# A two-layer token tower: the second layer rebuilt around slots of two heads on array tiles

## Chip, cores and metric

The kernel runs on one core of a Trainium2 chip. The metric is the time of one execution on the device in microseconds (us). Three runs of the kernel before gave 8785.19, 8802.37 and 8821.44 us; the median is 8802.37 us.

## What is computed

The input is 16 sequences of 512 token ids. A first layer embeds them and runs a recurrent and windowed attention block and an expert block with gathers; it isn't touched here. The second layer takes the hidden rows h (16 x 512 x 128, float32) and adds two blocks to them. Both work on a layer norm of h:

```python
# attention: 8 heads of 64, full softmax over 512 keys
xn  = rms_norm(layernorm(h), gamma)
q,k,v = split(xn @ w_qkv)                      # 8 heads x 64 each
q,k = q*cos + rot(q)*sin, k*cos + rot(k)*sin   # rot: (x0,x1) -> (-x1,x0)
h   = h + softmax(q @ k.T / 8) @ v @ w_out
# top-16 attention: 8 heads of 16
x   = layernorm(h);  x = x + conv3(x) + pos_b
q,k,v = split(x @ qkv_w.T + qkv_b)             # 8 heads x 16 each
# for every query only the 16 largest of 512 logits take part in the softmax
h   = h + softmax_top16(q @ k.T * 128**-0.5) @ v @ wo_w.T + wo_b
```

For each sequence both blocks have 8 heads x 4 chunks of 128 queries = 32 score tiles of 128 x 512. Below, "a" is the first block and "f" is the second.

## The kernel before

The program is `layer0` and then `layer1`, with the hidden rows passed through DRAM. All of the change is in `layer1` (and in how `kernel` lays out its weights). Each engine has its own instruction list, written out by hand, and they meet at counting semaphores; each engine works strictly in the order of its list.

**The walk.** `rounds` runs one round for each sequence, with two rounds at each end written out and the rest in a loop of two rounds. A round is a `walk` of 32 steps (`UNITS`). In a step every engine does its tasks for one a unit and one f unit; a unit is one head of one chunk, chunks outermost. The f units come 42 steps behind (`UNITS + F_LAG`), since the second block needs the whole first block of its sequence. So the f branch goes on for 42 steps after the last a unit.

**One unit.** TensorE makes scores (`a_s` L1398, `f_sc` L1453) into one of three shared PSUM banks `SC`. For a, VectorE takes the row maximum (`a_m` L1661) and ScalarE the exponential with its sum (`a_e` L1531). For f, VectorE finds the 8 largest (`f_max1` L1667), strikes them out into `f_s` (`f_strike1` L1672), does it again (`f_max2` L1679, L1680), and multiplies the mask with ScalarE's exponential (`f_mask` L1689; exponential L1547). TensorE transposes the four 128 x 128 blocks of the probabilities (`turn` L1421) into `AT` or `FT`, ScalarE copies them out (`a_ev` L1537, `f_ev` L1553), and TensorE multiplies with the values (`a_v` L1407: 4 products, 64 columns; `f_v` L1464: 4 products, 17 columns). In float32 every product is two weight loads and two matmul records in the trace. The heads are separated by zeros: each head's keys lie in their own 128-row tile `k_t[h]`, `k_f[h]` of which the other heads' rows are zero, so every score product fills all 128 rows.

**Between the units** (`"piece"`). Everything else goes through one PSUM bank `R`, one user after the other. For the next sequence's a: norm, a sum of squares on ScalarE, a second norm, the transpose `turn_a` (L1344), sixteen projections `project` (L1354: q, swapped q, k, swapped k for each of 4 head pairs, from weights stored twice), each multiplied with its table by VectorE (`rotate` L1631) and added by GpSimd (L1318, L1323), and four value projections (L1363, copies L1510). For f: norm, `turn_f` (L1372), convolution on VectorE (L1647 to L1650), q and k (L1377, L1381), eight masked copies of k on ScalarE (`f_k` L1525), and values (L1386). After every 8 units the chunk's end runs: divide by the sum, transpose, output projection, residual, all in `AT` or `FT` (a: L1436, L1443; f: L1474, L1479; VectorE L1697, L1704, L1711, L1719). GpSimd adds the bias to the residual once for each sequence (L1309).

Before the first round `layer1` runs all pieces of sequence 0 back to back.

## Time and profile before

| | |
|---|---|
| median of the runs | 8802.37 us (8785.19 to 8821.44) |
| span of the profiled execution | 8782.5 us |
| layer 2 in it: last store of layer 1 to the end | 5516.6 to 8782.5 us |
| TensorE, matmul / weight load | 7318.8 us (83%) / 6312.4 us (72%) |
| VectorE | 6654.6 us (76%) |
| ScalarE | 3807.2 us (43%) |
| GpSimd | 4344.1 us (49%), nearly all of it gathers of layer 1 |

The profile records one execution from its first to its last instruction; no device time was given for that execution alone. Its span lies 2.7 us under the fastest of the three runs and 19.9 us under their median, so differences of the span are carried over to the median as they are. Records of matmuls overlap: the time that one takes from the engine is the distance between the starts of two neighbours, not its duration. The granted clock of TensorE is given as a share of 2.4 GHz; 0.50 means 1.2 GHz.

### The profile page before, as it was taken

What the parts mean: (1) busy time and instruction counts of PE and PEld (TensorE: products, weight loads), DVE (VectorE), ACT (ScalarE), POOL (GpSimd) and SP (SyncE); (2) the same over time, 40 slices, a digit from 0 to 9 for tenths busy, and PEclk for the clock granted to TensorE, in tenths of its full rate; (3) what the DMA queues carried; (4) which work ended last, traced back from release to release, by engine and by line L of the source; (5) the groups of instructions that cost most, each with busy time, mean ns of one, the idle gap of its engine ahead of it and who ended that gap; (6) DMA issues with size and microseconds to landing.
All of it is one profiled execution on the core that took longest, in us unless ns stands there. A gap on an engine that the chain in (4) does not pass through costs nothing. (4 is left out here: it accounts for less than half of the span.)

```text
span 8782.5 us, 150117 instructions
## 1 busy us (share of the span) xinstructions
PE 7318.8 (83%) x43392; PEld 6312.4 (72%) x43392; DVE 6654.6 (76%) x30393; ACT 3807.2 (43%) x11122; POOL 4344.1 (49%) x4445
## 2 busy tenths in 40 slices
PE   7888888788878878878778784689999999889997
PEld 7787787777777777777777774366666666666675
DVE  5777777777777777777777775377788878878888
ACT  3444444444444444444444442244444444444443
POOL 2777777777777777777777777200000000000000
PEclk7676776777777777777777776799999999999998
DMA  2333333333333333333333333000000000000000
GB/s 63 103 103 104 103 104 104 101 104 102 103 103 103 104 102 103 104 102 103 104 103 104 103 102 103 26 3 3 5 3 4 3 4 5 3 4 4 5 2 3
DMA packets 240514, 574.51 MB, mean 65 GB/s; under 512 B 71216, under 2 KB 106032, under 8 KB 239536
## 3 DMA queue, kind: packets, MB, share of 16 engines
q0 software_dynamic: 198656, 541.33, 21.4%
q1 hardware_dynamic: 41136, 25.90, 1.0%
q14 instruction: 555, 4.55, 0.2%
q8 instruction: 167, 2.74, 0.1%
HBM read 558.56 MB, written 8.39 MB: 65 GB/s over the span
## 5 line engine op out<-in xcount | busy, mean ns | idle before, releaser
L392 POOL DMA_INDIRECT rows<-experts_dram,idx_of x4096 | 3988.9, 974 | 1269.9 <-issue 1249.4
L546 PE MATMUL S<-rows,weights_diag_of 128*128 128x128 f32 x6144 | 1014.6, 342 | 322.6 <-ACT weights_diag_of L706 316.0
L942 DVE CUSTOM_DVE_ANT_0 rows<-rows,q_tok_of 128x128 f32<-128x128 f32 x4096 | 969.0, 286 | 364.3 <-DMA rows<-experts_dram,idx_of 363.9
L546 PEld LDWEIGHTS S<-rows,weights_diag_of 128*128 128x128 f32 x6144 | 986.0, 256 | 349.4 <-ACT weights_diag_of L706 315.7
L442 PEld LDWEIGHTS nr_bank<-h_t_of,w_hh 128*128 128x128 f32 x8192 | 1069.4, 209 | 217.9 <-DVE h_t_of L839 176.1
L442 PE MATMUL nr_bank<-h_t_of,w_hh 128*128 128x16 f32 x8192 | 1063.4, 272 | 149.1 <-DVE h_t_of L839 148.3
L706 ACT ACTIVATE weights_diag_of<-ident,val 128x128 f32<-128x128 f32 x3072 | 918.1, 389 | 30.3 <-DVE val L957 30.3
L1531 ACT ACTIVATE a_p<-SC,a_nmax 128x512 f32<-128x512 f32 x512 | 352.9, 689 | 1326.7 <-DVE a_nmax L1661 1326.7
L1318 POOL TENSOR_TENSOR q_t_seq<-q_t_seq,turned 128x512 f32<-128x512 f32 x64 | 80.9, 1264 | 1513.4 <-DVE turned L1631 1383.4
L1667 DVE MAX8 top_a<-SC 128x8 f32<-128x512 f32 x512 | 357.4, 698 | 470.9 <-PE SC L1453 454.7
L1407 PEld LDWEIGHTS AO<-v_a_seq,a_pt 128*128 128x128 f32 x4096 | 563.7, 203 | 198.3 <-issue 185.7
L442 PE MATMUL z_bank<-h_t_of,w_hh 128*128 128x16 f32 x4096 | 614.0, 284 | 0.0
L1464 PE MATMUL FO<-v_f_seq,f_pt 128*128 128x17 f32 x4096 | 568.4, 272 | 14.6 <-ACT f_pt L1553 14.6
L442 PEld LDWEIGHTS z_bank<-h_t_of,w_hh 128*128 128x128 f32 x4096 | 579.9, 218 | 0.0
L1464 PEld LDWEIGHTS FO<-v_f_seq,f_pt 128*128 128x128 f32 x4096 | 550.5, 208 | 39.6 <-ACT f_pt L1553 33.6
L1398 PE MATMUL SC<-k_t_seq,q_t_seq 128*128 128x512 f32 x1024 | 561.1, 632 | 11.8 <-issue 10.1
L637 ACT ACTIVATE tr<-r_in 128x64 f32<-128x64 f32 x512 | 131.8, 257 | 974.9 <-DVE r_in L820 974.9
L1407 PE MATMUL AO<-v_a_seq,a_pt 128*128 128x64 f32 x4096 | 547.9, 280 | 2.0 <-ACT a_pt L1537 2.0
L1453 PE MATMUL SC<-k_f_seq,q_f_seq 128*128 128x512 f32 x1024 | 547.3, 617 | 0.0
L1323 POOL TENSOR_TENSOR k_t_seq<-turned 64x512 f32<-64x512 f32 x128 | 161.4, 1261 | 579.2 <-DVE turned L1631 570.1
L1537 ACT COPY a_pt<-AT 128x512 f32<-128x512 f32 x512 | 300.4, 587 | 230.8 <-PE AT L1421 230.7
L1547 ACT ACTIVATE f_e<-SC,f_nmax 128x512 f32<-128x512 f32 x512 | 354.6, 693 | 100.6 <-DVEq L1678 98.5
(219 smaller groups left out, 14901.7 us busy)
## 6 DMA issues: line engine op xcount, KB each, us to landing
rows<-experts_dram,idx_of POOLq DMA_INDIRECT x4096
pe_rows<-pe_dram SPq DMA_DIRECT2D x64, 64.0 KB, 1.9
hidden<-h_of SPq DMA_DIRECT2D x64, 64.0 KB
h_a_seq<-hidden SPq DMA_DIRECT2D x16, 256.0 KB, 2.8
out<-f_out SPq DMA_DIRECT2D x16, 256.0 KB, 2.3
w_qkv<-qkv_dram SPq DMA_DIRECT2D x1, 1280.0 KB, 5.4
emb<-tok_w_dram,tile_ids POOLq DMA_INDIRECT x64, 2.5
rope<-rope_dram SPq DMA_DIRECT2D x1, 1024.0 KB, 7.9
```

The lines of the kernel that those rows point to most:

```text
L392: pool.indirect_dma_start(out=rows[:, j, :], out_offset=None, in_=d["experts"], in_offset=bass.IndirectOffsetOnAxis(ap=idx[par][:, j:j + 1 ...
L442: m = pe.matmul(out[:, k * B:(k + 1) * B], w_hh[:, c:c + P], prev[:, k, :], start=(k == 0 and g != 0), stop=True, skip_group_check=True)
L546: m = pe.matmul(S[0][:, 0:P], weights_diag[g % 2][:, j, :], rows[:, g * GS + j, P:2 * P], start=(g == 0 and j == 0), stop=(g == UP_GROUPS ...
L706: nc.scalar.activation(weights_diag[g % 2][:, j % GS, :], ident[:, :], ACT.Copy, scale=val[:, j:j + 1]).then_inc(diag_ready, 1)
L942: own.mark(V.tensor_tensor_reduce(row, row, q_tok[par][:, :], 1.0, 0.0, ALU.mult, ALU.add, xd[:, g * GS + j:g * GS + j + 1]))
L1398: pe.matmul(score_bank(u, "a")[:, :], q_t[par][:, h // 2, c * P:(c + 1) * P], k_t[par][:, h, :], start=True, stop=True).then_inc(a_scores, 1)
L1407: m = pe.matmul(AO[:, h * DH:(h + 1) * DH], a_pt[:, u % 2, j, :], v_a[par][:, j, h * DH:(h + 1) * DH], start=(h == 0 and j == 0), stop=(j ...
L1453: pe.matmul(score_bank(t, "f")[:, :], q_f[par][:, c * P:(c + 1) * P], k_f[par][:, h, :], start=True, stop=True).then_inc(f_scores, 1)
L1464: m = pe.matmul(FO[:, h * (HD + 1):(h + 1) * (HD + 1)], f_pt[:, u % 2, j, :], v_f[par][:, j, h, :], start=(h == 0 and j == 0), stop=(j == ...
L1531: nc.scalar.activation(a_p[:, u % 2, :], score_bank(u, "a")[:, :], ACT.Exp, bias=a_nmax[:, u % 2:u % 2 + 1], accum_out=a_sum[:, u:u + 1]). ...
L1547: nc.scalar.activation(f_e[:, u % 2, :], score_bank((u + F_LAG) % UNITS, "f")[:, :], ACT.Exp, bias=f_nmax[:, u % 2:u % 2 + 1]).then_inc(f_ ...
L1667: own.mark(V.max(top_a[:, u % 2, :], score_bank((u + F_LAG) % UNITS, "f")[:, :]))
```

## The change

- **Slots.** The walk becomes 16 slots for each sequence. A slot is two a units and two f units: the two heads of a pair (e = 0, 1) for one chunk of queries. Head pairs are the outer loop, chunks the inner one. f is 30 slots behind a.
- **Array tiles.** Score products use only the rows that hold data: for a 64 rows (heads at partitions 0 and 64), for f 32 rows (16 of them data, at partitions 0, 32, 64, 96) with an explicit tile position. The value product of a has values as weights (64 columns) and the transposed probabilities as moving operand (128 columns), and writes its head's 64 partitions of `AO`; the result is already transposed. The zeroed key tiles, their memsets and the eight masked copies of k go.
- **Banks.** `SA` and `SF` have two banks each, `TB` takes the transposes of both branches, `AO`, `FO` and `R` have one each. `R` has a fixed cyclic list of 26 uses per round (`R_USES`).
- **Rope.** q and k are projected once. ScalarE copies them to `raw`, two DMAs from the SP queue swap even and odd partitions into `swapped`, and GpSimd does two products and a sum (`rotate`). VectorE's `rotate` goes.
- **Mask product.** Struck logits are -2^64, and GpSimd multiplies them with the exponentials (`keep_top`); VectorE's `f_mask` goes. The factor cancels in the division.
- **Ends.** The sums of a pair are spread over partitions by 8 products with the identity (`spread_inv`), copied by ScalarE, and multiplied into `AO` by VectorE (`a_scale`) once for each pair. The output projections and residuals run once for each sequence instead of for each chunk.
- **Norms.** The two norms before a become one with a combined scale; norms and convolution are cut into small pieces that lie between the steps of the top-16 search.
- **Start.** Sequence 0 is prepared by slots 5 to 15 of a round that has nothing else.

```diff
-UNITS = CH * H
 DH, HD = 64, 16
-F_LAG = 10
+SLOTS1 = CH * H // 2
+F_SLOTS = 30
+LEAD, RAMP = 5, 4
+STRUCK = -(2.0 ** 64)
+R_USES = (("q1", 0), ("spread3", -1), ("k1", 0), ("f_k1", -2), ("v1", 0), ("f_o", -3), ("a_out", -1),
+          ("q2", 0), ("spread0", 0), ("k2", 0), ("f_out", -3), ("v2", 0), ("turn_f", -1),
+          ("q3", 0), ("spread1", 0), ("k3", 0), ("f_q0", -1), ("v3", 0), ("turn_a", 1), ("f_k0", -1),
+          ("q0", 1), ("spread2", 0), ("k0", 1), ("v0", 1), ("f_vals", -1), ("f_q1", -1))
...
+        SA, SF = banks("SA", 2), banks("SF", 2)
+        TB, AO, FO, R = banks("TB"), banks("AO"), banks("FO"), banks("R")
...
+            for t in range(LEAD, SLOTS1):
+                one(-1, 1, t)
+            for b in range(RAMP):
+                for t in range(SLOTS1):
+                    one(b, b % 2, t)
+            with eng.Fori(RAMP // 2, (B - 2) // 2) as i:
+                for t in range(SLOTS1):
+                    one(2 * i, 0, t)
+                for t in range(SLOTS1):
+                    one(2 * i + 1, 1, t)
+            for b in range(B - 2, B + 3):
+                for t in range(SLOTS1):
+                    one(b, b % 2, t)
...
+            def swap(w, b, s, j, done, filled_by):
+
+                before = 4 * s + j
+                wait_apart(sync, (weights_in, LOADS), (r_emptied, r_use(b, f"{w}{j}")),
+                           *(() if isinstance(before, int) and before == 0 else ((done, before),)))
+                src, dst = (raw[0], swapped[0]) if w == "q" else (raw[1], swapped[1])
+                for e in range(2):
+                    sync.dma_start(dst[e:P:2, :], src[1 - e:P:2, :]).then_inc(filled_by, 16)
+
+            def one(b, par, t):
+                s, j = next_heads(b, par, t)
+                if t % CH == 0 and there(s):
+                    swap("q", b, s, j, q_rotated, q_swapped)
+                if t % CH == 1 and there(s):
+                    swap("k", b, s, j, k_rotated, k_swapped)
...
+            def keep_top(i, n):
+
+                for e in range(2):
+                    pool.wait_ge(f_struck, 2 * n + e + 1)
+                    pool.wait_ge(f_exp, 2 * n + e + 1)
+                    wait(pool, f_turned, 2 * n + e - 3)
+                    pool.tensor_tensor(f_p[:, i % 2, e, :], f_s[:, i % 2, e, :], f_e[:, i % 2, e, :], ALU.mult
+                                       ).then_inc(f_probs, 1)
+
+            def rotate(w, b, s, j, moved, done):
+
+                side, dst = (0, q_t[j % 2]) if w == "q" else (1, k_t[j % 2])
+                pool.wait_ge(r_emptied, r_use(b, f"{w}{j}"))
+                wait(pool, a_scores, 2 * CH * (4 * s + j - 1))
+                own.mark(pool.tensor_tensor(dst[:, :], raw[side][:, :], rope[:, 2 * side, :], ALU.mult))
+                pool.wait_ge(moved, 32 * (4 * s + j + 1))
+                own.mark(pool.tensor_tensor(swapped[side][:, :], swapped[side][:, :], rope[:, 2 * side + 1, :], ALU.mult))
+                own.wait()
+                pool.tensor_tensor(dst[:, :], dst[:, :], swapped[side][:, :], ALU.add).then_inc(done, 1)
...
+                if p := pair_at(b, par, t, F_SLOTS + 1):
+                    keep_top(p[2], p[3])
+                s, j = next_heads(b, par, t)
+                if t % CH == 1 and there(s):
+                    rotate("q", b, s, j, q_swapped, q_rotated)
+                if t % CH == 2 and there(s):
+                    rotate("k", b, s, j, k_swapped, k_rotated)
+                if t == 7 and there(b - 1):
+                    residual_f(b, par)
...
+            def project_v(b, s, j):
+                fill(b, f"v{j}")
+                for c in range(CH):
+                    m = pe.matmul(R[:, c * P:(c + 1) * P], xn_t[:, c * P:(c + 1) * P], w_qkv[:, 2, j * P:(j + 1) * P],
+                                  start=(c == 0), stop=True, skip_group_check=True)
+                m.then_inc(r_filled, 1)
+
...
+            def spread_inv(b, s, j):
+
+                fill(b, f"spread{j}")
+                pe.wait_ge(a_inv_ready, 4 * s + j + 1)
+                for c in range(CH):
+                    for e in range(2):
+                        m = pe.matmul(R[e * DH:(e + 1) * DH, c * P:(c + 1) * P],
+                                      a_inv[:, 2 * c + e:2 * c + e + 1].to_broadcast([P, DH]), ident[:, :],
+                                      start=(c == 0), stop=True, skip_group_check=True)
+                m.then_inc(r_filled, 1)
...
+            def a_s(s, par, i, n):
+                j, c = divmod(i, CH)
+                if c == 0:
+                    pe.wait_ge(q_rotated, 4 * s + j + 1)
+                    pe.wait_ge(k_rotated, 4 * s + j + 1)
+                for e in range(2):
+                    half = slice(e * DH, (e + 1) * DH)
+                    wait(pe, a_exp, 2 * n + e - 1)
+                    pe.matmul(SA[:, e * T:(e + 1) * T], q_t[j % 2][half, c * P:(c + 1) * P], k_t[j % 2][half, :],
+                              start=True, stop=True).then_inc(a_scores, 1)
+
+            def f_sc(s, par, i, n):
+                p, c = divmod(i, CH)
+                if i == 0:
+                    pe.wait_ge(r_emptied, r_use(s + 1, "f_k0"))
+                if i == 8:
+                    pe.wait_ge(r_emptied, r_use(s + 2, "f_k1"))
+                for e in range(2):
+                    g = 2 * (p % 2) + e
+                    rows = slice(g * 32, (g + 1) * 32)
+                    wait(pe, f_exp, 2 * n + e - 1)
+                    pe.matmul(SF[:, e * T:(e + 1) * T], q_f[rows, p // 2, c * P:(c + 1) * P], k_f[rows, p // 2, :],
+                              start=True, stop=True, tile_position=(g * 32, 0)).then_inc(f_scores, 1)
...
+            def turn_a(i, n, e, f_units):
+
+                pe.wait_ge(a_exp, 2 * n + e + 1)
+                wait(pe, a_t_ready, 2 * n + e)
+                if e == 0:
+                    wait(pe, f_t_ready, f_units)
+                for c in range(CH):
+                    m = pe.transpose(TB[:, c * P:(c + 1) * P], a_p[:, e, c * P:(c + 1) * P], ident[:, :])
+                m.then_inc(a_turned, 1)
...
+            def a_v(s, par, i, n):
+                j, c = divmod(i, CH)
+                pe.wait_ge(a_t_ready, 2 * n + 2)
+                if c == 0:
+                    wait(pe, a_norm, 4 * s + j)
+                    pe.wait_ge(r_emptied, r_use(s if j else s - 1, f"v{j}"))
+                for k in range(CH):
                     for e in range(2):
                         half = slice(e * DH, (e + 1) * DH)
...
+                        m = pe.matmul(AO[half, c * P:(c + 1) * P], v_a[j % 2][:, k, half], a_pt[:, i % 2, e, k, :],
+                                      start=(c == 0 and k == 0), stop=(k == CH - 1), skip_group_check=True)
...
+            def one(b, par, t):
+                if a := pair_at(b, par, t, 0):
+                    a_s(*a)
+                turned = pair_at(b, par, t, 1)
+                if turned:
+                    turn_a(turned[2], turned[3], 0, 2 * pairs_by(b, t, F_SLOTS + 3))
+                if f := pair_at(b, par, t, F_SLOTS):
+                    f_sc(*f)
+                if turned:
+                    turn_a(turned[2], turned[3], 1, 0)
+                first_use(b, par, t)
+                if a := pair_at(b, par, t, 2):
+                    a_v(*a)
+                turned = pair_at(b, par, t, F_SLOTS + 2)
+                f = pair_at(b, par, t, F_SLOTS + 3)
+                if turned:
+                    turn_f(turned[2], turned[3], 0, 2 * pairs_by(b, t, 1))
+                if f:
+                    f_v(*f, 0)
+                if turned:
+                    turn_f(turned[2], turned[3], 1, 0)
+                if f:
+                    f_v(*f, 1)
+                second_use(b, par, t)
 
             pe.wait_ge(weights_in, LOADS)
             pe.wait_ge(weights_ready, 1)
-            for _, _, f in pre_a:
...
+            def one(b, par, t):
+                turned, a = pair_at(b, par, t, 1), pair_at(b, par, t, 0)
+                for e in range(2):
+                    if turned:
+                        keep_a(turned[2], turned[3], e)
+                    if a:
+                        exp_a(a[0], a[2], a[3], e)
+                first_use(b, par, t)
+                turned, f = pair_at(b, par, t, F_SLOTS + 2), pair_at(b, par, t, F_SLOTS)
+                for e in range(2):
+                    if turned:
+                        keep_f(turned[2], turned[3], e)
+                    if f:
+                        exp_f(f[2], f[3], e)
+                second_use(b, par, t)
 
             nc.scalar.preload_act_table_set("exp_and_others")
...
+            def f_negate(n):
                 own.wait()
-                for c in range(CH):
-                    own.mark(V.bn_aggr(mv[:, c, :], stats[:, c, :]))
+                wait(dve, f_probs, 2 * n - 2)
+                own.mark(V.tensor_scalar(f_nmax[:, :], top_a[:, :, 0], -1.0, None, ALU.mult))
+
+            def f_strike1(i, n, e):
                 own.wait()
-
-            def apply_norm(src, dst, mv, rstd):
-                for c in range(CH):
-                    own.mark(V.tensor_scalar(dst[:, c, :], src[:, c, :], mv[:, c, 0:1], rstd[:, c:c + 1],
-                                             ALU.subtract, ALU.mult))
+                V.match_replace(f_s[:, i % 2, e, :], top_a[:, e, :], SF[:, e * T:(e + 1) * T], STRUCK).then_inc(f_first, 1)
+
+            def f_max2(i, n, e):
+                wait_apart(dve, (weights_in, LOADS), (f_first, 2 * n + e + 1))
+                own.mark(V.max(top_b[:, e, :], f_s[:, i % 2, e, :]))
+
+            def f_strike2(i, n, e):
+                own.wait_lag(1 - e)
+                V.match_replace(f_s[:, i % 2, e, :], top_b[:, e, :], f_s[:, i % 2, e, :], STRUCK).then_inc(f_struck, 1)
...
+            def one(b, par, t):
+                if t == 0:
+                    own.wait()
+                    own.restart()
+                if a := pair_at(b, par, t, 0):
+                    a_m(a[3], 0)
+                    a_m(a[3], 1)
+                ends(b, par, t)
+                f = pair_at(b, par, t, F_SLOTS)
+                if f:
+                    f_max1(f[3], 0)
+                    f_max1(f[3], 1)
+                piece(b, par, t, 0)
+                if f:
+                    f_negate(f[3])
+                    f_strike1(f[2], f[3], 0)
+                    f_strike1(f[2], f[3], 1)
+                piece(b, par, t, 1)
+                if f:
+                    f_max2(f[2], f[3], 0)
+                    f_max2(f[2], f[3], 1)
+                piece(b, par, t, 2)
+                if f:
+                    f_strike2(f[2], f[3], 0)
+                    f_strike2(f[2], f[3], 1)
 
             dve.wait_ge(weights_in, LOADS)
             own.mark(V.tensor_scalar(w_qkv[:, :, :], w_qkv[:, :, :], gamma[:, 0:1], float(D) ** 0.5, ALU.mult, ALU.mult))
-            own.mark(V.tensor_scalar(f_bk[:, :], head_rows[:, :], f_bqk[:, 1:2], None, ALU.mult))
-            own.mark(V.tensor_scalar(f_bqk[:, 0:1], f_bqk[:, 0:1], float(D) ** -0.5, None, ALU.mult))
+            own.mark(V.tensor_scalar(f_bqk[:, 0:2], f_bqk[:, 0:2], float(D) ** -0.5, None, ALU.mult))
```

## Rows read from the trace of the kernel before

**Rows 1.** The page: busy time of the whole span.
```profile
PE 7318.8 (83%) x43392; PEld 6312.4 (72%) x43392; DVE 6654.6 (76%) x30393; ACT 3807.2 (43%) x11122; POOL 4344.1 (49%) x4445
```

**Rows 2.** Busy time by stretch, ending in clock, DMA share and GB/s.
```profile
5516.00:5602.00 86.00, 42.52 (x44) 10.77 (x44) 20.68 (x62) 5.74 (x14) 23.52 (x17) 0.50 0.13 43
5602.00:5709.00 107.00, 102.59 (x569) 69.58 (x570) 46.99 (x105) 52.70 (x123) 15.18 (x12) 0.98 0.00 1
6289.00:8221.00 1932.00, 1773.25 (x9989) 1315.31 (x9989) 1552.78 (x3912) 909.38 (x1879) 165.79 (x129) 0.93 0.01 4
8607.00:8782.00 175.00, 131.88 (x601) 93.38 (x599) 143.44 (x355) 55.57 (x95) 1.05 (x1) 0.77 0.01 4
```

**Rows 3.** GpSimd's residual sum, once for each sequence: min/median/max ns, first and last start.
```profile
L1309 POOL TENSOR_TENSOR h_f_seq<-h_mid,f_bo x16: 1268/1600/1605, 5709.2 to 8606.5; 128x512 f32<-128x512 f32 x16
```

**Rows 4.** Timeline of TensorE in a dense step: start, us, operation.
```profile
7004.16 1.00 PE L1407 MATMUL AO<-v_a_seq,a_pt 128*128 128x64 f32 x8
7005.00 1.02 PE L1464 MATMUL FO<-v_f_seq,f_pt 128*128 128x17 f32 x8
7005.86 0.63 PE L1421 MATMUL AT<-ident,a_p 128*128 128x128 f32 x4
7006.33 0.60 PE L1421 MATMUL FT<-ident,f_p 128*128 128x128 f32 x4
7006.77 1.02 PE L1398 MATMUL SC<-k_t_seq,q_t_seq 128*128 128x512 f32 x2
7007.63 1.02 PE L1453 MATMUL SC<-k_f_seq,q_f_seq 128*128 128x512 f32 x2
```

**Rows 5.** TensorE's waits, 6200 to 8200 us: total us, times, longest.
```profile
PE R L1386 <- ACT k_f_seq L1525: 49.3, 10, 4.9
PE R L1372 <- DVEq L1642: 38.4, 10, 3.8
PE R L1377 <- DVE x_f L1650: 34.9, 10, 3.5
```

**Rows 6.** Stretches of 4 us around one of these waits, columns as in rows 2.
```profile
6325.00:6329.00 4.00, 0.00 (x0) 0.00 (x0) 3.86 (x9) 4.00 (x7) 0.00 (x0) 1.00 0.00 0
6329.00:6333.00 4.00, 3.67 (x18) 3.67 (x18) 0.12 (x1) 2.50 (x6) 0.00 (x0) 0.52 0.00 0
```

**Rows 7.** Timeline of VectorE, dense, late in the f-only tail.
```profile
8709.21 0.68 DVE L1689 SCALAR_TENSOR_TENSOR f_p<-f_s,f_e 128x512 f32<-128x512 f32 x1
8709.81 0.69 DVE L1679 MAX8 top_b<-f_s 128x8 f32<-128x512 f32 x1
8710.53 0.09 DVE L1680 MATCH_VALUE_LOAD f_s<-top_b,f_s 128x8 f32 x1
...
8711.20 0.69 DVE L1667 MAX8 top_a<-SC 128x8 f32<-128x512 f32 x1
```

**Rows 8.** Groups by line and shape, 6289 to 8221 us: busy us, mean ns, idle before.
```profile
L1407 PEld LDWEIGHTS AO<-v_a_seq,a_pt 128*128 128x128 f32 x2520 | 349.8, 204 | 119.7 <-issue 119.2 <-ACT a_pt L1537 0.5
L1531 ACT ACTIVATE a_p<-SC,a_nmax 128x512 f32<-128x512 f32 x315 | 217.1, 689 | 863.4 <-DVE a_nmax L1661 863.4
L1531 ACT ACTIVATION_READ_ACCUMULATOR a_p<-SC,a_nmax 128x1 f32 x314 | 61.3, 195 | 0.0
L1553 ACT COPY f_pt<-FT 128x512 f32<-128x512 f32 x314 | 187.1, 596 | 8.0 <-PE FT L1421 8.0
L1323 POOL TENSOR_TENSOR k_t_seq<-turned 64x512 f32<-64x512 f32 x80 | 100.9, 1261 | 387.3 <-DVE turned L1631 381.6
```

**Rows 9.** Timeline of the first sequence's projections: third and fourth of sixteen.
```profile
5550.90 2.08 PE L1354 MATMUL R<-xn_t,w_qkv 128*128 128x512 f32 x2 [0.78 <-DVE turned L1631]
...
5553.76 2.08 PE L1354 MATMUL R<-xn_t,w_qkv 128*128 128x512 f32 x2 [0.78 <-DVE turned L1631]
```

**Rows 10.** DMA issues: KB each, median us to landing.
```profile
h_a_seq<-hidden SPq DMA_DIRECT2D x16, 256.0 KB, 2.8
```

More of the change, by code:

```diff
@@ L1481, in _ @@
[L1481 to L1486 removed]
+                m.then_inc(r_filled, 1)
@@ L1733, in _ @@
             own.wait()
             dve.sem_inc(weights_ready, 1)
-            dve.wait_ge(cleared, 5)
-            for _, _, f in pre_a:
-                f(0, 0)
-            own.wait()
-            rounds(dve, lambda b, par: walk(b, par, tasks, pre_a + pre_f, own))
+            dve.wait_ge(cleared, 3)
+            rounds(dve, one)
 def build(nc, d, out):
```

794 lines of the change are left out of this document (368 added, 426 removed).

## The prediction

> **What bounds the kernel now.** I read the page first: TensorE has the most busy time, but over both layers together [rows 1], which settles nothing. Only layer 2 changes, so I cut its 3266 us (5516.6 to 8782.5) into stretches [rows 2]: a start of 86 us in which every engine is mostly idle and the clock is at 0.50, a stretch with attention alone, the body, and an f-only end of 175 us. The body repeats: GpSimd's residual sum starts at 5709.2 the first and 8606.5 the sixteenth time [rows 3], so one sequence takes 2897.3 / 15 = 193.15 us. In ten of them TensorE is busy 1773 of 1932 us, VectorE 1553, ScalarE 909, GpSimd 166 [rows 2]. So TensorE bounds the body, with VectorE (155 us for each sequence) the next.
>
> What TensorE must issue is read from the starts of neighbours in a dense step [rows 4]: value product of a 0.84 us (8 records, 0.105 each), of f 0.86 (8 records; 17 columns cost as much as 64, so the weight load sets it), transposes 0.47 and 0.44, a score product 0.86. A step is 4.33 us, 32 steps 138.6. Beside them a sequence has 20 projections of 512 columns (17.2), four chunk ends of a (0.46 + 0.84 each, 5.2) and of f (0.3 each, 1.3), two transposed norms (0.9), f's q and k (1.7) and values (0.8): together 165.7 us at full clock. The other 27.4 of 193.15 are two things. TensorE sits idle 15.9 us per sequence (1932 - 1773, over ten), mostly at f's projections: ten waits of up to 4.9, 3.8 and 3.5 us, on the eight masked k copies, the norm and the convolution [rows 5]. And the mean clock is 0.93 [rows 2], so 14% of the time is at 1.2 GHz, which costs half of 27 us. Rows 6 show the order: 4 us without a matmul at clock 1.00, then 0.52 [rows 6].
>
> **The change, part by part**, for one sequence, then the ends.
>
> *TensorE, amount.* The 32 a and 32 f units stay, at the same records: scores 27.5 + 27.5, transposes 29.1, value products 26.9 + 27.5 = 138.5. (The swapped a product moves 128 columns per record where the load of 128 columns used to set 0.105; a transpose with 128 columns costs 0.11 [rows 4], so it is priced the same.) Beside them: 8 projections of q and k instead of 16 (6.9), values 3.4, spread 4 x 8 products x 0.21 = 6.7, output projection 3.4, three transposes 1.4, four f projections 3.4, f values and output 1.7: 26.9. Sum 165.4, the same as before. So without overlap between tiles the change gives TensorE nothing but fewer stalls.
>
> *TensorE, overlap.* No row shows two tiles at work at once, so it is bounded. Upper end: none, 165.4. Lower end: each pair in the time of one: scores save 27.5, value products 13.5, spread 3.4, leaving 121. In between lies what order allows: each product is two records on its own tile, issued one after the other, so of a score pair only the second record of head 0 and the first of head 1 can be side by side, which saves a quarter (13.7). The value products alternate between the halves, so each finds its neighbour free and half is saved (13.5), spread likewise (3.4). I take this: 134.8.
>
> The Trainium skill (TensorE: Matmul & The Clock Gate, Part 3) says that a product with few rows takes as long as a full one and that the gain is concurrency between tiles, 3.07x for four row tiles. By that the pairs would approach 121; no row here shows it.
>
> *TensorE, switches.* A slot changes the array's shape six times (64 rows, full, 32 rows, full, 64 columns, full), with two more in every fourth slot for spread: 104 a sequence. Lower end zero; upper end an unhidden weight load, 0.204 us [rows 8], 21 us. With nothing nearer I take half, 10. TensorE: 145 us, 9.06 us a slot.
>
> The Trainium skill (TensorEngine Tiling (Array Packing), Key Properties) states that a change of tiling mode drains TensorE, which speaks against this change; it gives no time. It is the last rival below.
>
> *VectorE.* Starts in a dense stretch: 0.60 from the mask product to the next, 0.72 where a search waits for its own result, 0.67 for load and strike [rows 7]. A slot has two maxima (1.2), two first searches with a wait (1.36), negate (0.16), two strikes (1.34), two second searches (1.2; the wait is covered by the other head), two strikes (1.34): 6.6, x 16 = 105.6. The rest is read off today's total: 155.3 less 32 steps of 3.94 (the same operations with the mask product, 126.1) and 16 rope products (9.6) leaves 19.6 for norms, convolution, sums and scalings; a norm less and sums by sequence instead of by chunk bring it to some 19. Total 125, or 7.8 a slot; the mask product (19) and rope (10) are what leaves.
>
> *ScalarE.* Two exponentials with sum (0.689 + 0.195), two without (0.69), four copies (0.596) [rows 8]: 5.5 a slot, 88, and 23 copies out of `R`, 14: 102. Not a bound. *GpSimd* gets 32 mask products and 24 rope operations at 1.26 [rows 8] and a residual: 72 us. They are hidden behind TensorE as long as a slot exceeds two mask products and three rope operations, 6.3. Queued behind a rope that waits for its swap are the next mask products, and behind those the transposes, which have one slot of slack. *SP* gets 16 swaps of 128 KB in place of none; a 256 KB load lands in 2.8 us [rows 10], a slot before use. `TB` alternates: four times 0.47 + 0.6 and a handover of some 0.2 is 5.1 a slot, less than 9. The waits of rows 5 have whole slots of slack now, and the masked copies are gone.
>
> *Start.* Sixteen projections 2.86 us apart (5550.90 to 5553.76) and the value projections fill 57 us [rows 9]. Three uses of `R` (8.6), one landing (2.8) and six GpSimd operations (7.6) stand in their place: 86 - 57 + 19 = 48.
>
> *a alone.* 107 us for the first 36 steps, 3.0 a step [rows 2], so 6.0 a slot; 30 slots, 180. *f alone.* 175 us for the last 42 steps is 4.2; less the mask product 3.6, 7.2 a slot; 35 slots, 252, and 4 for the last store.
>
> *Sum.* 256 slots hold a units and 226 of them f units too: 48 + 180 + 226 x 9.06 (2048) + 252 + 4 = 2532, against 3266: -734. The profiled span would become 8048; the median, 19.9 us above it, 8068.
>
> **The rivals.**
>
> *Pairs overlap fully and switches are free.* Then VectorE bounds: 7.9 a slot with small waits, 226 x 7.9 = 1785, layer 2 2269, time 7805. For it: VectorE's 125 lies close below. Against: the two records of each score product.
>
> *No overlap at all.* 165.4 is 10.34 a slot: 2337, layer 2 2821, time 8357; with 104 switches at 0.204, 186.6 or 11.66 a slot, 8655. For it: nothing in the trace shows overlap. The gain left is the stalls and half clock.
>
> *Nothing changes.* TensorE's lost 27 us could come back as waits at the shared `TB` bank or behind the long exponential, copy, transpose chain. It takes 12.3 us a slot (3266 - 484 = 2782 over 226). Against: I find no chain over 9 us in a slot.
>
> *Slower: the array empties at each switch.* In the body, at all 104 changes: if matmuls must drain and the next load can't be fetched ahead. Break-even is 12.3 x 16 = 197 us a sequence: from 165.4 that is 0.30 us a switch, from 134.8 it is 0.60. At 0.45 without overlap: 212 us, 13.26 a slot, layer 2 3481 and 9017. For it: each switch loses at least the prefetch that rows 4 show (loads hidden behind the previous product). Against: a lone load is 0.204, so 0.45 needs a full pass through the array on top.
>
> **How the numbers follow.** Middle case 0.47, 8068 (7950 to 8200); full overlap 0.17, 7805; none 0.23, 8357 to 8655; no change 0.04; slower 0.09. For 8 in 10 the range runs from just under the full case, 7780, to most of the case without overlap, 8560. A measurement tells 0.5% (44 us) from no change, so faster 0.87, same 0.03, slower 0.10.
>
> **What would show it.** The residual sum on GpSimd should repeat every 145 us. In a dense slot the two score products should start 0.43 us closer than 1.72 for the pair; a spacing of 0.86 and no gap at shape changes gives the first rival; 0.2 us and more at each change the last. VectorE should be busy about 85% of the body, the clock near 1.00, no wait over 3 us. I am wrong if VectorE waits for GpSimd or ScalarE rather than for scores, if the clock falls in the body because only parts of the array work, or if the period is under 125 us.

## The result and the profile after

Four runs of the changed kernel took 8067.77 to 8088.64 us, median **8077.93 us**; four of the kernel before, on the same chip, 8785.19 to 8821.44, median 8801.91. The ratio is 0.9184 (95% interval 0.9161 to 0.9206), so 8.2% faster. The forecast was 8068, its range 7780 to 8560.

The page of the kernel after, busy time of the whole span (8083.7 us), answers to [rows 1]:

```profile
PE 6841.3 (85%) x44352; PEld 5890.3 (73%) x44352; DVE 6194.3 (77%) x29017; ACT 3775.3 (47%) x10994; POOL 5222.4 (65%) x5147
```

First, layer 1 is cut off: its last store and, below, GpSimd's residual sum, once for each sequence, as in [rows 3].

```profile
5528.68 0.33 SPq L364 DMA_DIRECT2D hidden<-h_of  x1
```
```profile
L1318 POOL TENSOR_TENSOR h_f_seq<-h_mid,f_bo x16: 1259/1272/1287, 5681.6 to 7891.7; 128x512 f32<-128x512 f32 x16
```

Layer 2 takes 8083.7 - 5528.7 = 2555 us in place of 3266, 711 less; layer 1, untouched, was 12 us longer in this execution. The mean of the fifteen distances is (7891.7 - 5681.6) / 15 = 147.3 us, before 193.15. But in both kernels the first and the last distance are short, since not all the work of a full round stands in them: 120.9 and 128.6 us here, 169.8 and 170.1 before. The body itself is read from ten distances inside, between the third and the thirteenth residual sum, after and before:

```profile
L1318 POOL TENSOR_TENSOR h_f_seq<-h_mid,f_bo x11: 1259/1271/1287, 5948.6 to 7468.5; 128x512 f32<-128x512 f32 x11
```
```profile
L1309 POOL TENSOR_TENSOR h_f_seq<-h_mid,f_bo x11: 1597/1600/1602, 6074.4 to 8047.3; 128x512 f32<-128x512 f32 x11
```

So a sequence takes **152.0 us** in the body, before 197.3. Busy time by stretch, in the columns of [rows 2]: these ten sequences after and before, then, for the kernel after, what follows the last residual sum.

```profile
5948.60:7468.50 1519.90, 1449.01 (x10758) 1003.91 (x10760) 1295.36 (x3121) 901.50 (x1832) 711.03 (x572) 0.96 0.05 19
```
```profile
6074.40:8047.30 1972.90, 1810.09 (x10163) 1341.20 (x10162) 1578.49 (x3981) 925.01 (x1911) 167.39 (x131) 0.93 0.01 4
```
```profile
7892.00:8081.00 189.00, 186.78 (x736) 145.50 (x736) 129.40 (x315) 61.84 (x101) 58.36 (x47) 0.50 0.01 2
```

The reader is to see three things. TensorE's idle time fell from 16.3 to 7.1 us a sequence. VectorE is busy 129.5 us of 152.0, 85%. And the end, where f runs alone, has TensorE busy for 99% of the time at a granted clock of 0.50, its lower level (1.2 GHz), where before it had 0.77 [rows 2]. What TensorE waits for, 6300 to 7700 us (total us, times, longest), against [rows 5]:

```profile
PE R L1353 <- DVE f_out L1706: 15.9, 9, 1.8
PE AO L1458 <- issue: 11.8, 6, 2.0
PE SA L1413 <- issue: 11.4, 4, 3.2
PE TB L1446 <- POOL f_p L1299: 9.3, 9, 1.4
```

The waits of 35 to 49 us on masked copies, norm and convolution are gone.

Where the body's 45.3 us a sequence went can be added up. At clock 0.50 products take about twice the time (a score pair 2.01 us in place of 1.06), so a mean clock below 1 costs about period x (1 - clock), and busy time less that is what TensorE must issue at full clock. Before: 181.0 busy, 13.8 for the clock, 167.2 to issue. After: 144.9, 6.1 and 138.8. So 28.4 us come from a shorter issue, 9.2 from less idle time and 7.7 from the clock. The clock is given to two digits, so each of these sums holds to about 0.8 us.

A slot without other work, timeline of TensorE at full clock, against [rows 4] (start, us, operation, records):

```profile
7814.72 1.13 PE L1426 MATMUL SF<-k_f,q_f 32*128 32x512 f32 x4
7815.78 0.66 PE L1436 MATMUL TB<-ident,a_p 128*128 128x128 f32 x4
7816.36 1.09 PE L1458 MATMUL AO<-a_pt,v_a 128*64 128x128 f32 x16
7817.39 0.66 PE L1446 MATMUL TB<-ident,f_p 128*128 128x128 f32 x4
7817.88 0.96 PE L1471 MATMUL FO<-v_f_seq,f_pt 128*128 128x17 f32 x8
```

The pair of score products (four records) takes 7815.78 - 7814.72 = 1.06 us where two products took 1.72, and 16 records of the a value product 1.03 where they took 1.68.

### The profile page after: what moved, and what is told of

Same layout as the page of the kernel before. It is cut to its first block and busy times, and to the rows that moved or that the text cites. A ratio compares the mean times of both kernels' runs of the same rounds, so it can differ in the third digit from the quotient of the medians.

```text
span 8083.7 us, 152053 instructions
## 1 busy us (share of the span) xinstructions
PE 6841.3 (85%) x44352; PEld 5890.3 (73%) x44352; DVE 6194.3 (77%) x29017; ACT 3775.3 (47%) x10994; POOL 5222.4 (65%) x5147
## 5 line engine op out<-in xcount | busy, mean ns | idle before, releaser
L1299 POOL TENSOR_TENSOR f_p<-f_s,f_e 128x512 f32<-128x512 f32 x512 | 639.9, 1269 | 1260.8 <-DVE f_s L1688 1066.2
L1649 DVE TENSOR_REDUCE a_nmax<-SA 128x1 f32<-128x512 f32 x512 | 328.9, 684 | 313.2 <-PE SA L1413 312.5
L1436 PEld LDWEIGHTS TB<-ident,a_p 128*128 128x128 f32 x2048 | 221.3, 144 | 422.1 <-issue 384.9
L1597 ACT COPY a_pt<-TB 128x512 f32<-128x512 f32 x512 | 299.7, 585 | 439.0 <-PE TB L1436 435.5
L1603 ACT COPY f_pt<-TB 128x512 f32<-128x512 f32 x512 | 300.3, 587 | 314.5 <-PE TB L1446 313.6
L1611 ACT ACTIVATE a_p<-SA,a_nmax 128x512 f32<-128x512 f32 x512 | 355.1, 694 | 112.2 <-DVE a_nmax L1649 100.4
L1617 ACT ACTIVATE f_e<-SF,f_nmax 128x512 f32<-128x512 f32 x512 | 355.2, 694 | 106.6 <-DVE f_s L1680 106.5
L1671 DVE MAX8 top_a<-SF 128x8 f32<-128x512 f32 x512 | 330.2, 686 | 77.1 <-PE SF L1426 76.4
L1446 PE MATMUL TB<-ident,f_p 128*128 128x128 f32 x2048 | 359.1, 302 | 24.9 <-POOL f_p L1299 18.8
L1436 PE MATMUL TB<-ident,a_p 128*128 128x128 f32 x2048 | 345.7, 293 | 30.3 <-ACT a_pt L1597 22.2
```

Source lines behind the costliest of these rows:

```text
L1299: pool.tensor_tensor(f_p[:, i % 2, e, :], f_s[:, i % 2, e, :], f_e[:, i % 2, e, :], ALU.mult).then_inc(f_probs, 1)
L1436: m = pe.transpose(TB[:, c * P:(c + 1) * P], a_p[:, e, c * P:(c + 1) * P], ident[:, :])
L1446: m = pe.transpose(TB[:, c * P:(c + 1) * P], f_p[:, i % 2, e, c * P:(c + 1) * P], ident[:, :])
L1617: nc.scalar.activation(f_e[:, i % 2, e, :], SF[:, e * T:(e + 1) * T], ACT.Exp, bias=f_nmax[:, e:e + 1]).then_inc(f_exp, 1)
L1649: V.tensor_reduce(a_nmax[:, e:e + 1], SA[:, e * T:(e + 1) * T], AX, ALU.max, negate=True).then_inc(a_max, 1)
L1671: own.mark(V.max(top_a[:, e, :], SF[:, e * T:(e + 1) * T]))
```

## The experiments

Each kernel is the one after with one edit, except e9, which edits the kernel before. e1, e2, e3, e5 and e9 compute something else than the reference; they serve for their time alone. "All 15" is the mean distance of GpSimd's residual sums, in which the texts written before the runs count; "period" is the mean of the ten inside, "busy" TensorE's for one of them, "clock" theirs; "end" is the time after the last residual sum. e5, e6 and e8 leave the body as it is and have periods of 151.1 to 153.4, so a difference of a microsecond or two in that column says nothing. The edits are shortened: `..` stands for arguments left out.

| run | us | ratio to before | all 15 | period | busy | clock | end, clock |
|---|---|---|---|---|---|---|---|
| after | 8078 | 0.918 | 147.3 | 152.0 | 144.9 | 0.96 | 189, 0.50 |
| e1 scores on all rows | 8171 | one run | 155.3 | 159.8 | 157.7 | 0.99 | 150, 0.89 |
| e2 values on all columns | 8213 | one run | 155.3 | 159.9 | 156.2 | 0.98 | 187, 0.51 |
| e3 both heads on the same rows | 8443 | one run | 167.0 | 171.1 | 169.9 | 0.98 | 227, 0.50 |
| e4 mask product on VectorE | 8236 | 0.937 | 157.5 | 161.9 | 147.4 | 0.94 | 199, 0.50 |
| e5 no swap copies | 8073 | 0.918 | 148.7 | 153.4 | 146.8 | 0.95 | 188, 0.50 |
| e6 dense products in the end | 8071 | 0.918 | 146.8 | 151.6 | 145.1 | 0.96 | 186, 0.80 |
| e7 tiled products grouped | 8173 | 0.929 | 151.2 | 154.3 | 145.4 | 0.96 | 205, 0.54 |
| e8 end on all rows | 8047 | 0.914 | 146.9 | 151.1 | 144.0 | 0.97 | 157, 0.85 |
| e10 another order | 8111 | 0.922 | 148.0 | 152.2 | 146.5 | 0.96 | 202, 0.54 |
| e11 e8 and e10 | 8050 | 0.916 | 147.8 | 152.4 | 146.7 | 0.96 | 148, 0.89 |

**Does the overlap exist, and where? e1, e2, e3.**

```diff
-    pe.matmul(SA[..], q_t[j % 2][half, ..], k_t[j % 2][half, :], ..)
+    pe.matmul(SA[..], q_t[j % 2][:, ..], k_t[j % 2][:, :], ..)         # e1; SF likewise, all rows
-    m = pe.matmul(AO[half, ..], v_a[j % 2][:, k, half], ..)
+    m = pe.matmul(AO[:, ..], v_a[j % 2][:, k, :], ..)                  # e2; the spread likewise
-    half = slice(e * DH, (e + 1) * DH);  g = 2 * (p % 2) + e
+    half = slice(0, DH);                 g = 2 * (p % 2)               # e3
```

> Both kinds of score products use all 128 rows of the array, so that no row tiles and no shape changes are left around them; each head's scores then hold the sum over the heads that share the rows (this part of the computation is changed). Overlap theory (two tiles run side by side, a pair costs 0.86 us, and going into and out of a tiled shape costs some 0.3 us together): a pair goes from 1.06 to 1.72 us, and two changes into and two out of a tiled shape are saved, so a slot grows by about 1.1 us, a sequence from 147 to 165 us, the whole from 8078 to about 8340 us. Rival (what the change gained is stalls, not overlap): the period stays within 3 us of 147. For the f-only tail, where the clock stands at 0.50 for its whole length: if it depends on how many rows the score products fill, the clock there goes back to 0.9 or more and a slot falls from 7.0 to about 5.7 us; if not, it stays at 0.50 and the slot grows to about 8.7 us.

> Value products of a and the spread of the sums use all 128 columns of the array, the rest as in the changed kernel (each head's rows of the attention output are overwritten by a product over both heads' values, so that output differs). Overlap theory: the 16 records of a value pair go from 0.84 to 1.68 us, less 0.2 to 0.3 for a shape no longer entered and left; with the spread 0.6 to 0.8 us a slot, a sequence 157 to 160 us, the whole about 8240 us. Rival (column tiles don't overlap, the 0.105 us per record was never the bound): unchanged within 20 us.

> Score products keep their 64 and 32 rows and all shape changes, but both heads of a pair use the rows of the first, so that nothing can run beside it (both heads get the same scores). Overlap theory: each pair goes from 1.06 to about 1.9 us, a slot grows by 1.7 us, a sequence from 147 to 172 to 175 us, the whole to about 8480 us. Rival (a product on 64 or 32 rows is itself twice as fast, whatever its neighbour): the pair stays at 1.06 us and the time at 8078 us within 20.

TensorE's timeline in e1, then in e3: a score pair and its follower.

```profile
6816.10 1.88 PE L1413 MATMUL SA<-k_t,q_t 128*128 128x512 f32 x4
6817.81 0.60 PE L1436 MATMUL TB<-ident,a_p 128*128 128x128 f32 x4
```
```profile
6813.43 1.98 PE L1413 MATMUL SA<-k_t,q_t 64*128 64x512 f32 x4
6815.35 0.65 PE L1436 MATMUL TB<-ident,a_p 128*128 128x128 f32 x4
```

On all rows a pair takes 1.71 us (some up to 1.82). On the same 64 rows it takes 1.92, though each product is as small as in the kernel after. So a small product is no faster; the gain comes from its neighbour on other rows. That is 1.92 - 1.06 = 0.86 us a pair, a whole product: **the pair overlaps fully**. The difference of 0.2 between 1.92 and 1.71, with the next start 0.1 late as well (f's score pair starts 0.58 us after the transposes before it have started, in e1 0.44), is the price of the shape. The four records of the pair in e3, one by one, show where the 0.2 lies:

```profile
6813.43 0.69 PE L1413 MATMUL SA<-k_t,q_t 64*128 64x512 f32 x1
6813.97 0.59 PE L1413 MATMUL SA<-k_t,q_t 64*128 64x512 f32 x1
6814.40 0.59 PE L1413 MATMUL SA<-k_t,q_t 64*128 64x512 f32 x1
6814.83 0.59 PE L1413 MATMUL SA<-k_t,q_t 64*128 64x512 f32 x1
```

The starts are 0.54, 0.43, 0.43 and, to the transposes at 6815.35, 0.52 us apart: one 0.1 follows the first record of the visit, the other its last. In e2 the 16 value records take 1.79 us (6819.44 to 6821.23) against 1.03; half of 1.79 is 0.90, so if the column tiles overlap fully too, the price within their visit is 0.13.

The periods add up. The issue at full clock is 138.8 after, 156.1 in e1, 153.0 in e2 and 166.5 in e3. From the kernel after, e3 should add 32 pairs x 0.86 = 27.5 and adds 27.7. e1 should add 27.5 less 32 spared shapes at 0.3, 17.9, and adds 17.3. e2 spares 20 visits (16 slots of values, 4 of spread) and pays 0.76 less the 0.1 of entering for each, 13.2, and adds 14.2. As whole times e2 and e3 came close to what was expected. e1 came far under, 8171 for 8340, although its issue rose by just the 1.1 us a slot that was expected. What the expectation had not counted is the clock, which costs 1.6 us a sequence in place of 6.1, and idle time, 2.1 in place of 7.1: the period grew by 7.8 and not by 17.3. And the end, at clock 0.89, is 39 us shorter:

```profile
5974.90:7572.50 1597.60, 1576.57 (x10772) 1114.42 (x10768) 1299.25 (x3121) 903.49 (x1831) 710.43 (x571) 0.99 0.05 18
8016.00:8166.00 150.00, 134.04 (x730) 95.12 (x728) 133.45 (x317) 59.10 (x101) 58.69 (x48) 0.89 0.01 3
```

**How much of the gain is stalls? e9**, on the kernel before, with one masked key tile in place of eight.

```diff
-                for h in range(H):
+                for h in range(1):          # and k_f[par][:, 0, :] in every f score product
                     nc.scalar.activation(k_f[par][:, h, :], R[:, :], ..)
```

> The kernel before with one masked copy of f's keys instead of eight; all heads use it (seven heads' keys are left out, the number of score products is the same). It takes away the longest of the three waits of TensorE in a sequence, 4.9 us, and with it some of the 14% of the time at the lower clock. Overlap theory: a sequence falls from 193 to 184 to 188 us, the whole to 8670 to 8740 us, so most of the change's gain must come from elsewhere. Rival (the change's gain is mainly that these waits go): below 8600 us.

8698.13 us against 8786.12 beside it, 88 less; the mean distance is 187.5 us, inside 190.9 in place of 197.3. Both times are single runs, and four runs of the kernel before lie 36 us apart. The copies' wait fell from 49.3 us in 2000 [rows 5] to this:

```profile
PE R L1386 <- ACT k_f_seq L1525: 2.5, 10, 0.3
```

So the masked copies were about one eighth of the gain. The waits on norm and convolution were not taken away by themselves; by the sum above idle time and clock together are 16.9 us of the 45.3 a sequence.

**What the move to GpSimd is worth, and what the swap copies cost. e4, e5.**

```diff
-    pool.tensor_tensor(f_p[..], f_s[..], f_e[..], ALU.mult)
+    V.scalar_tensor_tensor(f_p[..], f_s[..], 0.1 * STRUCK, f_e[..], ALU.is_le, ALU.mult)   # e4
-    sync.dma_start(dst[e:P:2, :], src[1 - e:P:2, :])                                       # e5
```

> The mask product of the second layer goes back from GpSimd to VectorE, in one instruction with the comparison, as before the change. My theory: VectorE's busy time a sequence goes from 125 us by 32 instructions of about 0.59 us to 144 us, still just under the 147.3 us of the period; with so little room left waits appear, so between no change and +60 us, while GpSimd's busy time in the body falls from 72 us a sequence to about 31 us and the slots with the f half alone stay at 7.0 us. Rival (VectorE then sets the pace by its queue): period 150 to 155 us, +60 to +130 us, and waits of TensorE on VectorE named.

> The swap copies of layer 2 and the wait for them are left out, so the rotary step reads the unswapped rows (the rotated q and k are therefore not the reference's; every product keeps its size). My theory: the copies land in 2.0 us and lie beside other work, and no wait of TensorE in the body names them, so the same within 0.3%. Rival (the copies and their wait hold back GpSimd's mask products behind them, which hold the turn of the f probabilities): the idle time of TensorE of 5.6 us a sequence falls by most of itself, 1% or 80 us faster.

In e5 GpSimd's second product reads `raw` in place of `swapped`, so its work is the same. e4 took 8235.56 us, 158 more. I had expected 0 to 60; even the rival's 60 to 130 is too little, though TensorE's waits on VectorE are there as it said. Its body:

```profile
5950.70:7569.70 1619.00, 1473.64 (x10761) 1022.63 (x10761) 1485.98 (x3441) 903.80 (x1830) 319.93 (x250) 0.94 0.05 18
```

VectorE's busy time rose by the 19 us that were worked out, to 148.6 a sequence, under the old period of 152.0. Yet the period is 161.9: with 92% busy VectorE is not full, but what follows it comes late. TensorE's idle time goes from 7.1 to 14.5 us a sequence, most of it in these waits (6300 to 7700 us):

```profile
PE R L1351 <- DVE f_out L1713: 43.0, 8, 5.7
PE TB L1444 <- ACT a_pt L1595: 30.0, 9, 3.7
```

e4 adds the work at one place of VectorE's order, behind the row maxima of the next slot. How much of the 158 us is the amount of work and how much the place was not tried.

e5 took 8073.25 us (0.918, 0.9159 to 0.9201): the swaps and the wait for them cost nothing that shows. They land in 2.0 us in the kernel after (KB each, median us to landing):

```profile
swapped_q<-raw_q SPq DMA_DIRECT2D x128, 128.0 KB, 2.0
```

**Can the shape changes be saved? e7, e10.** The order of TensorE in a slot, `|` where the shape changes:

```diff
- SA | turn a | SF | turn a | AO | turn f, FO, turn f, FO |          (after)
+ SA | SF | AO | turn a, FO, turn a, turn f, FO, turn f |            (e7)
+ SA | SF | turn a, FO, turn a | AO | turn f, FO, turn f |           (e10)
```

In e7 VectorE also scales a finished head pair of a before the row maxima of the slot.

> TensorE's order in a slot is changed so that the score products of both halves and the value products of a, which use tiled shapes, stand together, followed by the turns of the probabilities (full shape) and the value products of f: two changes between tiled and full shape fewer a slot; VectorE's scaling of a head pair comes before the row sums of the next. My theory: entering and leaving a tiled shape costs 0.3 us together, two of three such pairs a slot go, 0.3 to 0.6 us a slot, 5 to 10 us a sequence, so 8000 us within 40. Rival (the new order brings the turns closer to what they wait for): waits of TensorE on ScalarE and GpSimd take the gain back, same or slower, and the idle time of TensorE rises from 5.6 us a sequence by as much as the issue falls.

> TensorE's order in a slot: score products of a and f side by side, then turn a, values f, turn a, values a, turn f, values f, turn f, so that some other product stands between any two turns (they share one bank, which ScalarE must empty), and one change from full to tiled shape fewer than in the kernel after. From the run with all three tiled groups together: leaving a tiled shape costs 0.2 us whatever follows, entering one from the full shape 0.1 us, and two turns in a row a wait of 0.8 us. My theory: 0.1 us a slot less and no new wait, 1.6 us a sequence, so 15 to 30 us faster than the kernel after, 8055 us. Rival (the f values now come a turn earlier, nearer to VectorE's normalisation of the pair before, and the scores of a wait longer for the exponent): no gain or up to 40 us slower.

Both were slower than the kernel after: 8172.75 us (0.9267 to 0.9314) and 8111.35 (0.9224, 0.9212 to 0.9237), where some 8000 and 8055 were expected. TensorE's timeline in e7:

```profile
7875.19 1.13 PE L1413 MATMUL SA<-k_t,q_t 64*128 64x512 f32 x4
7876.25 1.13 PE L1426 MATMUL SF<-k_f,q_f 32*128 32x512 f32 x4
7877.31 1.09 PE L1458 MATMUL AO<-a_pt,v_a 128*64 128x128 f32 x16
7878.33 0.66 PE L1436 MATMUL TB<-ident,a_p 128*128 128x128 f32 x4
7878.82 0.96 PE L1471 MATMUL FO<-v_f_seq,f_pt 128*128 128x17 f32 x8
7879.75 0.63 PE L1436 MATMUL TB<-ident,a_p 128*128 128x128 f32 x4
7881.15 0.63 PE L1446 MATMUL TB<-ident,f_p 128*128 128x128 f32 x4 [0.77 <-ACT a_pt L1597]
```

A score pair followed by another tiled shape still takes 1.06 us. So the 0.2 is paid in each of the two score shapes, whatever stands before and after it; only the 0.1 on entering from the full shape is spared, twice a slot. Against that stands a new wait of 0.77 us: two transposes in a row need the one bank `TB`, which ScalarE must empty in between. The slot is 7883.10 - 7875.19 = 7.91 us, in the kernel after 7.09.

e10 keeps something between any two transposes, and its wait moved elsewhere, to VectorE's normalisation of the f accumulator, 27.4 us from 6300 to 7700:

```profile
PE FO L1471 <- DVE f_o L1698: 27.4, 32, 3.0
```

The period stayed at 152.2, TensorE's issue came out at 140.4 in place of 138.8 instead of falling by 1.6, and the end grew from 189 to 202 us. Time is lost inside groups of records, which count as busy: from 6300 to 7700 us 31% of f's score pairs take more than 1.2 us to the next start (1.06 is the usual), in the kernel after 9%. In the end 14 of 22 take 3.34 us in place of 2.01 (8008.18 to 8011.52; but 8018.43 to 8020.44). By the program the second product of a pair waits for ScalarE's exponential of the slot before; that this is the cause was not tried by itself.

**The half clock of the end. e6, e8, e11.** In the kernel after, f-only slots follow each other at 7.0 us, later only where other products stand between them, without a gap (TensorE's timeline):

```profile
8006.11 2.08 PE L1426 MATMUL SF<-k_f,q_f 32*128 32x512 f32 x4
8008.12 1.11 PE L1446 MATMUL TB<-ident,f_p 128*128 128x128 f32 x4
...
8013.14 2.08 PE L1426 MATMUL SF<-k_f,q_f 32*128 32x512 f32 x4
```

```diff
+    for _ in range(2):                                       # e6: each f-only slot, result unused
+        pe.matmul(SA[:, 0:T], w_qkv[:, 0, 0:P], xn_t[:, :], start=True, stop=True)
+    for g in range(4):                                       # e8: last two sequences; k_z zeroed at the start
+        nc.scalar.activation(k_z[rows, w, g, :], R[rows, :], ..)
-    pe.matmul(SF[..], q_f[rows, ..], k_f[rows, p // 2, :], tile_position=(g * 32, 0))
+    pe.matmul(SF[..], q_f[:, ..], k_z[:, p // 2, g, :])      # e8, last two sequences
```

> In the 27 slots with the f half alone at the end, two more products of 128x128 by 128x512 a slot, whose result is not used. At the clock of 0.50 which this stretch shows they would cost about 1.7 us each, 3.4 us a slot. My theory (the granted clock of this stretch hangs on how many rows the score products fill, as the run with score products on all rows showed, 0.89 there): the clock rises to 0.9 or more, a slot then has 3.9 us of its own and 1.7 us of the two, 5.6 us against 7.0 us, some 35 us faster in the whole. Rival (the clock stays at 0.50 whatever is added): a slot of 10.4 us, 90 us slower.

> For the last two sequences alone ScalarE writes each head's rows of k into its own zeroed copy, and the score products of f use all 128 rows, as before the change; no product is added and the output is the reference's. A full clock a pair then takes 1.7 us instead of 0.9. My theory (the half clock of the end comes with score products that fill 32 rows and nothing else beside them): the clock of the end is about 0.9 as in the run with score products on all rows, the end after the last residual sum takes 150 to 160 us instead of 189, and the whole 30 to 40 us less. Rival (the row count was not it, the score products of the a half in the body of that run were): the end stays at 0.50 and gets slower by 27 slots of 1.7 us, +45 us.

> Both edits together: if each does what the theory says, 8020 us within 20; if the gains do not add, no less than the better of the two alone.

In e6 the clock of the end rose to 0.80, but the two products took back what it gave: 186 us in place of 189, the whole 8070.79 us (0.9181, 0.9151 to 0.9211), no gain that can be told. e8 adds nothing, it only fills the rows:

```profile
7888.10:8045.00 156.90, 141.32 (x732) 103.23 (x730) 133.78 (x317) 63.34 (x107) 58.66 (x47) 0.85 0.01 3
```

A score pair costs 1.7 us instead of 1.06 at full clock, and yet the end is 32 us shorter, as expected. **e8 is the fastest kernel of this study: 8046.86 us, 0.9141 of before (0.9127 to 0.9155)**, an interval that lies just under that of the kernel after; the step from 8078, some 30 us, is of the size that its end shows. VectorE, 85% busy there, is now close to setting the pace. With the order of e10 added (e11, 8050.31 us, 0.9142 to 0.9167) the end is 148 us and the body no better; the 8020 us expected for both together were missed.

That score products fill more rows is what e8 changes, but it also makes the pairs longer. e3 separates the two: its pairs run one after the other as in e8, yet on 32 rows, and the clock of its end is 0.50:

```profile
8301.42 3.78 PE L1426 MATMUL SF<-k_f,q_f 32*128 32x512 f32 x4
8305.13 1.11 PE L1446 MATMUL TB<-ident,f_p 128*128 128x128 f32 x4
```

## Why the prediction was right, step by step

**The sign and the middle case held**, 8078 against 8068. That they lie 10 us apart is in part luck: layer 2 took 23 us more than the sum, layer 1 took 12 more, and the median lies 6 us under the profiled execution, where the forecast had added 20. The parts of layer 2 in the profiled execution, predicted and measured:

| part | predicted | measured | read from |
|---|---|---|---|
| start | 48 | 33 | store 5528.7, first a score 5561.7 |
| a alone, 30 slots | 180 | 160 | first f score 5722.0 |
| body, 226 slots | 2048 | 2115 | last a score 7828.8, and its slot |
| f alone and last store | 256 | 247 | end 8083.7 |

- **TensorE 145 us a sequence: 152.0, by terms that partly cancelled.** Over the whole body, the slots without all their work included, it is 2115 / 226 = 9.36 us a slot for 9.06. The step that failed is "only the second record of head 0 and the first of head 1 can be side by side, which saves a quarter". e3 and the 1.06 of a pair show full overlap. I had reasoned that a tile's two records must be issued one after the other; TensorE's timeline of after shows two records start together, and the other two 0.53 us later:

```profile
6803.46 0.70 PE L1413 MATMUL SA<-k_t,q_t 64*128 64x512 f32 x2
```
```profile
6803.99 0.59 PE L1413 MATMUL SA<-k_t,q_t 64*128 64x512 f32 x2
```

The amount is then 121, the prediction's own lower end, not 134.8. The 13.8 too many covered two thirds of what three terms had too little: switches, 138.8 - 121 = 17.8 in place of 10; idle, 7.1 in place of 0; and the clock, 6.1 in place of 0.
- **"One sequence takes 193.15."** That reading took the two short distances in. Inside it is 197.3, with VectorE at 157.8 and not 155.3. The sum for TensorE was built from single products and did not suffer; its 165.7 us of issue for the kernel before stands beside 167.2.
- **Switches, half of 0.204 each.** Over the 104 changes it is 0.17 a change for the 0.1 taken, and it isn't even: 0.2 within a score shape, 0.1 on entering from the full one. For 52 visits at 0.3 that is at most 15.6 of the 17.8; the rest is not assigned. The last rival (0.45 a change) fell.
- **"By that the pairs would approach 121."** The issue without switches did. The Trainium skill (TensorE: Matmul & The Clock Gate, "Why this matters for your kernels") says that a single product on few rows is no faster and that the gain is concurrency; e3 against the kernel after agrees, 1.92 us against 1.06.
- **A drain at each change.** e1 spared 32 tiled shapes a sequence, and 0.3 us for each closes its sum to 0.6 us. The Trainium skill (TensorEngine Tiling (Array Packing), Key Properties) says that changing the tiling mode drains the engine; that a change costs time agrees, about 0.3 us for each tiled score shape here. Whether a drain is the reason no run shows.
- **The first rival (7805) fell although its overlap came true.** It needed free switches too. The period stays 22.5 us a sequence above VectorE's 129.5: switches, idle and clock.
- **VectorE 125 us, 85% busy; ScalarE 102 us; GpSimd 72, hidden.** Measured are 129.5 (85%), 90 and 71. The mask product on GpSimd held back TensorE for 9.3 us of 1400. e4 shows what the move was worth, against a product at that place of VectorE's order: 158 us, of which the sum had counted none, since it let TensorE alone set the pace. With VectorE at 92% there are waits before it is full.
- **"The clock near 1.00, no wait over 3 us."** 0.96 and 3.2 us. Behind such a gap lies the clock loss, stretches of 4 us in the columns of [rows 2]:

```profile
6932.00:6936.00 4.00, 3.74 (x40) 3.44 (x39) 3.88 (x11) 3.15 (x7) 0.28 (x1) 1.00 0.02 4
6936.00:6940.00 4.00, 1.54 (x4) 0.51 (x4) 0.22 (x1) 0.15 (x1) 2.20 (x2) 0.52 0.04 12
6940.00:6944.00 4.00, 4.00 (x12) 1.70 (x11) 1.70 (x4) 1.27 (x3) 0.00 (x0) 0.50 0.00 0
```

- **f alone, 7.2 a slot.** The value was near (7.0) and its reason wrong. I took 4.2 a step less the mask product, a VectorE price; but TensorE sets it, at half clock. At full clock its part of a slot is half of 7.0 and VectorE would lead, as e8 and e11 show.
- **Start and a alone** took 35 us less than the sum, and so covered half of the 67 us that the body took more: a slot alone takes 5.3 us, not twice the step of before.

## What to carry to other kernels

Small products side by side on an array overlap whole, but each visit to a tiled shape costs about 0.3 us (float32, full clock), of which 0.2 is paid whatever stands before and after it: put many products into a visit. Look at the granted clock of each stretch before tiling it: in the end of this kernel the untiled form, whose score pairs take 1.7 us in place of 1.06, was the faster. An engine with a fixed order can hold the others up before it is full: 19 us a sequence more on VectorE, to 92%, cost 158 us here, more than the 88 of the masked copies. And take a period from distances between full rounds: the mean of all fifteen was 2 to 3% too short.

## What the runs showed that was not expected

**A clock at its lower level under a busy engine.** TensorE was at 0.50 for the whole 189 us of the end with 99% busy and waits of 1.4 us in all, and in e3 for 227. With the score products on all rows it was 0.85 and 0.89. The 99% is counted at the lower clock: at full clock the same products would fill about half of the 189 us, an estimate from the 7.0 us of a slot. The Trainium skill (TensorE: Matmul & The Clock Gate, Part 1) says that activity releases the throttle; this stretch was busy throughout and stayed at the lower level, so here the measurement decides.

**Small VectorE instructions stand still beside a GpSimd product.** The negation `f_nmax` takes 0.17 us by the median and up to 1.30; its mean is 396 ns in the body. From 6600 to 7000 us each small VectorE instruction on SBUF operands that was longer than 0.2 us, 24 of them, had started within a GpSimd product and ended 0.01 to 0.04 us after it (start, us):

```profile
6835.69 1.28 POOL L1309 TENSOR_TENSOR swapped_q<-swapped_q,rope 128x512 f32<-128x512 f32 x1
6835.94 1.05 DVE L1720 TENSOR_SCALAR nt_f<-nt_f 128x4 int32<-128x4 int32 x1
6837.03 0.17 DVE L1721 TENSOR_SCALAR rs_f<-nt_f 128x4 int32<-128x4 int32 x1
6837.05 1.28 POOL L1311 TENSOR_TENSOR q_t<-q_t,swapped_q 128x512 f32<-128x512 f32 x1
6837.32 1.03 DVE L1676 TENSOR_SCALAR f_nmax<-top_a 128x2 f32<-128x2 f32 x1
```

The first two rows end at 6836.97 and 6836.99, the last two at 6838.33 and 6838.35. The maxima and searches keep their 0.68 us. The Trainium skill (SBUF — State Buffer, "SBUF: two separate sides") describes a port pair that the two engines hold one at a time for a whole instruction, and these rows agree. Here it costs only VectorE's slack; what it costs where VectorE leads was not tried.
